# Third graph layer on Trainium2: 79 tiles of edges in given order with results scattered to slots, in place of 84 tiles in slot order, and gathers written out without copied index columns

### What is the reference?

```python
N = h.shape[0]
src, dst = (edge_index[0], edge_index[1])
kv_in = jnp.concatenate([h[src], edge_feat], axis=-1)          # 10000 x (512 + 128)
k = _mlp(kv_in, hk_W1, ..., hk_W2, hk_b2).reshape(-1, NH, HEAD)  # two matmuls, layer norm between
v = _mlp(kv_in, hv_W1, ..., hv_W2, hv_b2).reshape(-1, NH, HEAD)
q = _mlp(h, hq_W1, ..., hq_W2, hq_b2).reshape(-1, NH, HEAD)
logits = jnp.sum(q[dst] * k, axis=-1) / np.float32(np.sqrt(HEAD))
mx = jax.ops.segment_max(logits, dst, num_segments=N)
ex = jnp.exp(logits - mx[dst])
den = jax.ops.segment_sum(ex, dst, num_segments=N)
alpha = ex / den[dst]
m = alpha[..., None] * v
out = jax.ops.segment_sum(m, dst, num_segments=N).reshape(N, OUT)
out = _mlp(jnp.concatenate([out, h], axis=-1), no_W1, ...)
return out + h
```

### Which lines change?

The edge stage of layer three no longer runs over the 84 padded tiles in slot order, but over ET = 79 tiles of edges as they are given.

- Attributes are then consecutive rows, and SP loads them by plain DMAs. POOL gathers by `osrc` and `odst`.
- A tile's values (128 rows of 2 KB) and its logits (128 rows of 64 bytes) are written by POOL, in two indirect DMAs, to the rows that a third column, `oslot`, names. `vout` has four buffers (in `t0`) in place of two.
- PE's transpose of the logits (`row`), ACT's copy of them (`row_out`) and SP's two writes per tile are gone.
- Slots without an edge must hold zeros: in `ffn` SP fills `vd` (22.0 MB) and `lgd` (10,752 rows of 64 bytes).
- `segment_softmax` of layer three reads `lgd`, with all 16 logits of a slot together, and DVE reorders them by one copy more.
- In `scatter_records` POOL keeps each turn's slots by one more copy (L520 of the new kernel). In `load_sorted` ACT, POOL and PE make `osrc`, `odst` and `oslot` from the inputs and the kept slots; DVE's two casts to `dstI` and `idI` are gone.
- `gather_loop`, in all six stages, is written out: 84 waits and 84 indirect DMAs with the index column taken straight from `srcI`, no copies and no loop.

```diff
 NT = EDGES // P + 1 + NB
+ET = -(-EDGES // P)
...
                 g.tensor_copy(e.recbuf[:, half, :, :], e.small[:, bass.ds(it * SC, SC), :]).then_inc(staged, 1)
                 hold(g, (slots, it + 1), (staged, it + 1))
+                g.tensor_copy(e.slotall[:, bass.ds(it * SC, SC)], e.slotbuf[:, half, :]).then_inc(kept, 1)
                 for j in range(SC):
...
-def gather_loop(g, e, name, fetches, free, got, extra=None, ring=RING, K=1):
...
-            hold(g, (free, first * K - S * K))
-            for k, (index, table, buf) in enumerate(fetches):
-                g.tensor_copy(e.idx[:, k, half, :], index[:, bass.ds(first, S)]).then_inc(cols, 1)
-            hold(g, (cols, it * (2 * F) + (half + 1) * F))
...
+def gather_loop(g, e, name, index, table, buf, free, got, ring=RING, K=1):
+
+    for t in range(NT):
+        if t >= ring:
+            g.wait_ge(free, (t + 1 - ring) * K)
+        g.indirect_dma_start(buf[:, t % ring, :], None, table[:, :],
+                             bass.IndirectOffsetOnAxis(ap=index[:, t:t + 1], axis=0)).then_inc(got[t % ring], 16)
...
+        @block.sync
+        def _(sp):
+            for k in range(NT // RING):
+                sp.dma_start(e.vd[k * RING * P:(k + 1) * RING * P, :].rearrange("(t p) n -> p t n", p=P),
+                             e.zeros[:, None, :].to_broadcast([P, RING, D])).then_inc(blank, 16)
+            sp.dma_start(e.lgd[0:SLOTS, :].rearrange("(p j) h -> p j h", p=P),
+                         e.zeros[:, None, 0:16].to_broadcast([P, SEG, 16])).then_inc(blank, 16)
+            sp.wait_ge(blank, 16 * (NT // RING + 1))
...
+            for s in range(-5, ET + 2):
+                t = s + 5
+                if t < ET:
+                    if t >= U:
+                        g.wait_ge(added, t + 1 - U)
+                    fetch(got[0], e.gkv, e.tkv, e.osrc, t)
+                t = s + 2
+                if 0 <= t < ET:
+                    if t >= U:
+                        g.wait_ge(lgr, (t + 1 - U) * PR)
+                    fetch(got[1], e.qg, e.tq2, e.odst, t)
+                t = s - 1
+                if 0 <= t < ET:
+                    g.wait_ge(lgr, (t + 1) * PR)
+                    put(lst, e.lgd, e.lg[:, t % U, 0:H], t)
+                    g.wait_ge(vo, t + 1)
+                    put(vst, e.vd, e.vout[:, t % U, :], t)
...
+            for t in range(ET):
+                n = min(P, EDGES - t * P)
+                if t >= U:
+                    sp.wait_ge(ta, t + 1 - U)
+                sp.dma_start(e.ea[0:n, t % U, :], e.attributes[t * P:t * P + n, :]).then_inc(egot[t % U], 16)
...
-            steps(pe, [(1, hidden), (4, attributes), (0, keys), (3, first), (0, values), (-1, row)])
+            steps(pe, [(1, hidden), (4, attributes), (0, keys), (3, first), (0, values)])
```

More of the change, by code:

```diff
@@ L567, in _ @@
             i.then_inc(emb, 1)
+            pe.wait_ge(widened, 1)
+            for k in range(3):
+                i = pe.transpose(e.ps[3][:, k * ET:(k + 1) * ET], e.ordF[:, k, :], e.ident[0:ET, 0:ET])
+            i.then_inc(across, 1)
         @block.vector
@@ L1195, in _ @@
         def _(g):
-            gather_loop(g, e, name, [(e.srcI, e.ts, e.gb0)], d2 if second else msg, [got.sems])
+            gather_loop(g, e, name, e.srcI, e.ts, e.gb0, d2 if second else msg, got.sems)
         @block.sync
@@ L1390, in l2_edges @@
     egot = e.landed()
-    vst = [e.sem(f"{name}_vst{r}") for r in range(2)]
-    rst = [e.sem(f"{name}_rst{u}") for u in range(U)]
-    (ta, eac, eal, m1, added, st, vare, sdr, norm, xnr, tx, rl, high, low, m2k, m2v, vo, lgr, rt, rc, cols) = (
+    vst, lst = e.landed(), e.landed()
+    (ta, eac, eal, m1, added, st, vare, sdr, norm, xnr, tx, rl, high, low, m2k, m2v, vo, lgr) = (
         e.sem(f"{name}_{f}") for f in ("ta", "eac", "eal", "m1", "added", "steps", "vare", "sd", "norm", "xn", "tx",
-                                       "relu", "high", "low", "m2k", "m2v", "vout", "logits", "rowt", "rowc", "cols"))
+                                       "relu", "high", "low", "m2k", "m2v", "vout", "logits"))
     M1 = e.psum[:, 512:1536]
@@ L1408, in steps @@
     def steps(eng, stages):
+        whole = ET // U - 1
         def ends(first, last):
@@ L1419, in steps @@
                     stage(T(it, u + lead))
[L1420 removed]
+        ends(whole * U, ET + 1)
     with nc.Block() as block:
@@ L1452, in _, with fetch @@
-            turns(g, NT // (2 * IS), turn)
-            hold(g, (lgr, (NT - IS - LAG) * PR))
-            g.tensor_copy(e.idx[:, 1, 0, 0:LAG], e.dstI[:, NT - LAG:NT]).then_inc(cols, 1)
-            hold(g, (cols, NT // IS * 3 + 1))
-            for j in range(LAG):
-                queries(0, j, NT - LAG + j)
+            def fetch(sem, buf, table, index, t):
+                g.indirect_dma_start(buf[:, t % U, :], None, table[:, :],
+                                     bass.IndirectOffsetOnAxis(ap=index[:, t:t + 1], axis=0)).then_inc(sem[t % U], 16)
@@ L1460, in _ @@
+            for u in range(U):
+                g.wait_ge(lst[u], 16 * len(range(u, ET, U)))
+                g.wait_ge(vst[u], 16 * len(range(u, ET, U)))
         @block.sync
         def _(sp):
[L1462 to L1467 removed]
@@ L1468, in _ @@
-            turns(sp, NI, turn)
-            for r in range(2):
-                sp.wait_ge(vst[r], 16 * (NT // 2))
-            for u in range(U):
-                sp.wait_ge(rst[u], 16 * NI)
+            for t in range(ET):
[3 more added lines that the diff above has]
+                sp.dma_start(e.ea[0:n, t % U, :], e.attributes[t * P:t * P + n, :]).then_inc(egot[t % U], 16)
         @block.tensor
@@ L1718, in program @@
         e.sem = sem
-        sems.landed = [ctx.enter_context(nc.semaphore(f"landed{k}")) for k in range(7 * U)]
+        sems.landed = [ctx.enter_context(nc.semaphore(f"landed{k}")) for k in range(9 * U)]
         sems.lent = 0
```

133 lines of the change are left out of this document (59 added, 74 removed).

### What does the profiler show before the change?

How to read it: one execution, slowest core, us unless ns; L and a number is a source line. 1 busy time by engine, 2 the same in 40 slices (tenths; PEclk the granted TensorE clock), 3 DMA queues, 4 the chain that set the end, 5 groups by cost and what they waited for, 6 DMA issues and landing times. The chain is left out here.

```text
span 2631.8 us, 39619 instructions
## 1 busy us (share of the span) xinstructions
PE 1987.8 (76%) x7874; PEld 1191.0 (45%) x7875; DVE 1423.0 (54%) x3379; ACT 831.4 (32%) x2050; POOL 882.6 (34%) x989
## 2 busy tenths in 40 slices
PE   5570089596698798976579999999996697634683
PEld 2220033253354443443258888888885353322341
DVE  5764477364200466851267777777775473310554
ACT  0210034200210102641167777777774002101000
POOL 0287065174000465620043333333330000066571
PEclk9795599798799899988789999999998798855796
DMA  1110365265200475633144444444441650010462
GB/s 51 58 40 7 104 190 172 70 181 159 114 0 3 146 207 154 197 77 128 61 140 139 140 142 137 138 142 142 142 141 52 225 187 0 32 25 6 126 173 72
DMA packets 137100, 290.92 MB, mean 111 GB/s; under 512 B 43594, under 2 KB 51376, under 8 KB 136397
## 3 DMA queue, kind: packets, MB, share of 16 engines
q0 software_dynamic: 60352, 183.84, 24.9%
q1 hardware_dynamic: 73644, 102.70, 12.0%
q10 hardware_dynamic: 3040, 3.65, 0.5%
HBM read 249.82 MB, written 40.20 MB: 110 GB/s over the span
## 5 line engine op out<-in xcount | busy, mean ns | idle before, releaser
L1018 PE MATMUL psum<-gb,oh 128*128 128x512 f32 x504 | 286.3, 659 | 0.0
L713 POOL COPY idx<-srcI 128x6 int32 (+1 forms) x84 | 20.8, 248 | 756.0 <-POOLq L221 319.2
L1541 ACT ACTIVATE units<-psum,bkvc,gkvc 128x128 f32<-128x128 f32 x672 | 239.6, 445 | 0.8 <-PE psum L1495 0.8
L1428 POOL DMA_INDIRECT qg<-d_tq,idx x84 | 79.3, 945 | 347.9 <-DVE lg L1601 346.6
L720 POOL DMA_INDIRECT gb<-d_ts,idx x168 | 159.8, 951 | 66.8 <-issue 40.2
L995 DVE TENSOR_TENSOR gb<-gb,wt 128x512 f32<-128x512 f32 x252 | 172.6, 685 | 0.1
L1297 PE MATMUL psum<-msgs,marks 128*128 128x512 f32 x336 | 167.7, 623 | 5.1 <-DVE msgs L1258 4.1
L993 DVE TENSOR_SCALAR oh<-lane,dloc 128x128 f32<-128x128 f32 x252 | 74.8, 297 | 175.8 <-PE psum L1018 71.5
L1015 PEld LDWEIGHTS psum<-wt,oh 128*128 128x128 f32 x504 | 93.3, 197 | 135.2 <-issue 133.9
L1533 ACT ACTIVATE hid<-hid,nb,rs 128x512 f32<-128x512 f32 x168 | 128.0, 809 | 53.1 <-DVE nb L1580 53.1
L1214 ACT ACTIVATE msgs<-t,srt 128x128 f32<-128x128 f32 x252 | 78.2, 388 | 200.1 <-DVE t L1242 192.7
(11 more groups left out here) (323 smaller groups left out, 4372.5 us busy)
## 6 DMA issues: line engine op xcount, KB each, us to landing
d_vd<-vout SPq DMA_DIRECT2D x84, 256.0 KB, 2.5
gb<-d_vd SPq DMA_DIRECT2D x21, 1024.0 KB, 5.5
W<-in_L_gnn_W SPq DMA_DIRECT2D x2, 4096.0 KB, 19.9
spread<-d_dlocd SPq DMA_DIRECT2D x6, 896.0 KB, 4.2
h3r<-d_h3d SPq DMA_DIRECT2D x84, 64.0 KB, 3.3
Wqkv<-in_L_gnn_Wqkv SPq DMA_DIRECT2D x1, 3072.0 KB
d_h3d<-h SPq DMA_DIRECT2D x21, 128.0 KB
gb<-d_ts,idx POOLq DMA_INDIRECT x168, 4.0
```

The source lines that it names most:

```text
L1018: pe.matmul(e.acc[:, bass.ds(blk * D, D)], e.oh[:, u, :], e.gb2[:, u, :], start=False, stop=True, skip_group_check=True).then_inc(used, 1)
L1541: i = a.activation(e.units[:, (4 * k + c) * P:(4 * k + c + 1) * P], e.ps[3 + k][:, c * P:(c + 1) * P], ACT.Relu, scale=e.gkvc[:, 4 * k + c ...
```

### What were the times without the change?

| | us |
|---|---|
| median of 3 runs | 2634.0 (2630.4 to 2636.6) |
| span of the profiled execution, first to last instruction | 2631.8 |
| PE busy | 1987.8 (76%) |
| DVE busy | 1423.0 (54%) |
| POOL busy | 882.6 (34%) |
| ACT busy | 831.4 (32%) |
| edge stage of layer three, first gather to last write of values | 1322.5 to 2019.5 |

### What did the forecast say?

The prediction took PE to bound the edge stage, POOL to pace a3 and the supply of rows to bind b0 and b3. Its terms summed to −84.3 us: span 2547.5, median about 2550 us, range 2533 to 2588.

### What happened to the run time?

Faster: a run takes 2.9% less time than it did.

| | before | changed |
|---|---|---|
| median, us | 2635.3 (4 runs) | 2559.1 (4 runs, 2554.3 to 2560.8) |
| ratio, 95% interval | | 0.9708 [0.9683, 0.9733] |
| span of the profiled execution, us | 2631.8 | 2559.1 |

The account below looks back on a forecast made before the run.

Parts of the forecast that it names:

- Transpose, 8.7: Edge stage: dropping PE's transpose of the logits saves 0.11 us a tile over 79 tiles, 8.7 us off.
- the loop of 7.20 us: Edge stage: PE transposes, DVE adds, ACT normalizes, PE transposes; next to bind, but shorter than 7.90 us of matmuls.
- POOL's part, 0: Edge stage: two gathers and two indirect writes need POOL 5.7 of 7.9 us a tile, so zero cost.
- Start −3.5, end +1, softmax +1: Edge stage starts sooner by plain loads, last values pass POOL, layer three's softmax gets a DVE copy: −3.5, +1, +1 us.
- a3, 10: Stage a3: written-out gathers start every 1.25 us, 10 us off (6 to 11).
- b0 and b3, 26: Stages b0 and b3: gathers start every 1.33 and 1.37 us, 13 us off each, 26 in all (10 to 34).
- PE with 1.22 does not stop that: Stages b0 and b3: PE at 1.22 us a tile does not stop gathers every 1.33 and 1.37 us setting the pace.
- the prediction's worst case: b0 and b3: every gather waits out a whole DVE multiply, 1.93 us each, 160 us a stage; not used in the sum.
- Records, +4: Records' stage: one more POOL copy in each of 10 turns, 0.4 us each, +4 us (2 to 11).
- Order tables, 0: Small loads, cast, transposes and copies lie beside DVE's building of softmax tables and `ohT`: zero; some 10 us without cover.
- Rival 5: Edge stage does not get shorter per tile: 8.7 us stay, 2559 us; inside the forecast's range, no chance of its own.
- Rival 2: b0, b3 and a3 bound otherwise (landing, contention, PE's registers): the 36 us don't come, about 2586 us; chance 0.13.

Follow-up runs that it names:

- experiment 6: Changed kernel with one 16-column transpose per tile put back on PE in the edge stage, waiting for nothing: mean 8.07 us a tile, 2558.7 us in one run.
- experiments 3 and 5: Keys' matmul waits only for DVE's multiply of the tile before: on the changed kernel 2553.5 us, 0.9687; on the kernel before 2632.5 us in one run.
- experiment 4: Changed kernel with the edge stage of PE, DVE and ACT written out for all 79 tiles, no hardware loop: 2555.3 us, ratio 0.9698.
- experiments 7 and 8: Changed kernel with POOL writing each tile's values two and four times, to as many tables: 2563.4 us in one run, and 2648.0 us.
- 10.3 alone: Kernel before with only the six gather loops written out: a3 107.0 us (117.3 before), whole 2607.2 us, ratio 0.9888.
- experiment 2: Changed kernel with the looped gathers and their index copies put back: 2591.0 us, ratio 0.9825.

### Why was the prediction right in most of its parts, and its gain 12 us too large?

- **Five tiles fewer, 40.1:** right. 5 × 8.00 = 40.0.
- **Transpose, 8.7:** 4.4 came. The price of 0.11 is confirmed (experiment 6). The step that failed is the search for what is late next: the prediction named the loop of 7.20 us and let PE stay the bound. I looked for a loop as long as PE's tile, and what was next was a single wait, the keys' for DVE's last logits' operation, that had been over by a margin of less than 0.11. The relaxed wait gets 4.3 back, and the same edit nothing per tile in the kernel before (experiments 3 and 5). DVE is late once per turn of the hardware loop, and at only four tiles without the loop (experiment 4); what delays it stays open.
- **POOL's part, 0:** right, with writes of 1.0 where I had taken 1.2 to 1.4 (experiments 7 and 8). Against the 64-byte rows stood the rule of the Trainium skill, page "DMA: Bandwidth & Descriptors", section "Specifications", on writes under 512 bytes. Here the logits' writes took 1.008 us on POOL and landed in 2.2, the 2 KB rows of values 0.988 and 2.7. Neither number shows a cost of the rule; as the two kinds of rows differ in bytes as well, a small one in the landing is not excluded.
- **Start −3.5, end +1, softmax +1:** right. The last weight's split to the first matmul took 9.8 and takes 5.8; the last values to b2's first division took 156.8 and take 159.3.
- **a3, 10:** right, 10.1; 10.3 alone.
- **b0 and b3, 26:** 19.2 came (7.6 and 11.6). The pace of the gathers was right, their count too; what failed was taking the distance of the gathers for the length of the stage. With 12 buffers POOL runs up to 12 tiles ahead while PE clears its sums. PE and DVE then had 15.3 us of work left after the last gather in b0, and 6.7 before. That distance, 8.6 us more, is what the faster gathers did not give. In the two terms the 13s should have been cut by it. The step "PE with 1.22 does not stop that" failed twice. It left out the 14 us before PE's first tile, and 1.22 was read from the quickest turn of four tiles: in the changed kernel, with rows waiting, a turn takes 4.86 to 5.60 us, 5.2 in the mean or 1.31 a tile, in b0 and b3 alike. By 1.22 a tile PE would have come to its last tile an estimated 116 us behind the first gather of b0, about 1 us later than the gathers allow (108.5, and 6.7 behind the last); it came to it after 124. In b2, whose rows come by plain DMAs, every turn takes 4.87; what adds 0.4 to a turn beside the gathers stays open.
- **Contention:** I let the gathers stretch to 1.03 and 1.07 us; their mean is 1.00 and 1.01, against 0.945 in the median of a3. The page "SBUF — State Buffer" of the Trainium skill, section "Who interferes with whom", speaks of waits behind a whole DVE instruction. The trace agrees for the gathers that meet one, as here:

```profile
569.79 0.68 DVE L1012 TENSOR_TENSOR gb<-gb,wt 128x512 f32<-128x512 f32 x1
569.92 1.37 POOL L740 DMA_INDIRECT gb<-d_tv,srcI  x1 [0.30 <-issue]
```

The gather ends 0.82 us behind the multiply (571.29 and 570.47). Of the 168 gathers of b0 and b3, 30 last over 1.02 us (53 in the kernel before); each of them began while a multiply ran and ended 0.81 to 0.83 us behind its end. So the wait of the prediction's worst case is real, but fewer than one gather in five last longer for it, and then only by what is left of the multiply.

- **Records, +4:** +0.7. The ten copies take 3.0 us, but POOL's idle time before its writes fell from 42.9 to 26.6, and 14.6 stand before the copies now (these wait for DVE's slots as the writes did). Net 1.3 of busy and idle time on POOL, and nothing behind the copy waits for it.
- **Order tables, 0:** not quite. The last operation on `ohT` is at 319.3, 319.5, 319.9 and 323.5 in the four kernels without them, and at 320.3 to 325.7 in the others (medians 319.7 and 322.2). Some 2 us may be theirs. Most of the rest of the 5.2 goes with the loads of 896 KB, which landed in 6.0 us here and in 4.5 with the same tables in experiment 2. No kernel has the tables alone, so this is not shown.
- **a0, p2, −2:** 1.0 in a0 (first gather to last product), nothing in p2.
- **Zero fill, 0:** right.

Rival 5 (the edge stage keeps its length per tile) was half true and inside the range. Rival 2 (bounded otherwise) was true for 7 of its 36 us, by PE's late start and its longer turns, and for none of the reasons that it gave. The total is nearer than the terms by some luck: the records cost 3.3 us less than forecast, which makes up for most of the 4.5 lost in the stage that has the order tables.

### What carries over to other kernels?

A faster producer in front of a ring shortens a stage only until the consumer's own work, counted from its first useful instruction, is what is left: take (start of the consumer + its work) beside (pace × number) and use the longer, with the mean pace of the consumer while its input lies waiting, not that of its quickest turn. When an instruction leaves the engine that sets the pace, look at each wait it stood in front of; a margin smaller than its duration is lost, and a semaphore that counts more than the last reader of the buffer is where to look. The cheap test of a bound is one small edit on both sides of a change: what is worth 9 to 14 us after and nothing before names the engine that took over.

### What did the runs show of the hardware?

In the edge stage and the gathers an indirect DMA costs POOL about the same in both directions: gathers of 32 bytes to 4 KB a row 0.95 to 0.97 us, writes of 64 bytes and 2 KB a row 1.01 and 0.99, and 0.30 us between two that wait for nothing. With seven of them in a row per tile the 64-byte writes rose to 1.15. The record writes (125 rows of 100 bytes) take more, 1.21 in the median. A gather that started with 0.2 to 0.66 us left of a DVE multiply of two inputs in SBUF ended 0.81 to 0.84 us behind the multiply's end (b0 and b3, in the kernel before and the changed one). The six clearing matmuls of 512 columns took 8.4 us with 4-byte zeros and 2.7 with 2-byte zeros, both with 0.50 of the clock granted in that stretch.
